# A selective scan on eight cores: B rows by DMA, both decays in PSUM, and a quarter of the C products on GpSimd

## The diff under test

- ScalarE copies all B rows of a layer to `b_rows`; the SyncE queue stores them in DRAM and, for each pair, loads two rows spread over 64 partitions each into one of three places. TensorE no longer spreads B and ScalarE no longer copies it.
- Decays go to `P_m` and `P_b` in turn.
- One ring of six buffers holds states; the product with C overwrites the state.
- For pairs 1, 5, ... 29 of a layer ScalarE copies `P_c` to `c_copy` and GpSimd forms both products. Such a pair is folded behind the next one.
- The weights of the second layer are loaded at the start and prepared in the first layer; B is dropped from `pick_w`, so two of the four second-part subtractions go. Several one-step semaphores are merged.

```diff
+RING = 6
+POOL_PAIRS = tuple(range(1, PAIRS, 4))
+def by_vector(n):
+    t, i = divmod(n + 1, UNITS)
+    full = sum(2 for j in range(PAIRS) if j not in POOL_PAIRS)
+    return t * full + sum(1 for k in range(i) if k // 2 not in POOL_PAIRS)
+def fold_order():
+    order = []
+    for j in range(PAIRS):
+        if j not in POOL_PAIRS:
+            order.append(j)
+        if j - 1 in POOL_PAIRS:
+            order.append(j - 1)
+    return order
+def folded_units(pair):
+    t, j = divmod(pair, PAIRS)
+    return t * UNITS + 2 * FOLD_ORDER.index(j) + 2
...
-        states = state[:, 0, :], state[:, 1, :], fourth[:, 0, :]
-        decays = P_m[:], fourth[:, 3, :]
+        b_slots = spare[:, 0, :], spare[:, 1, :], fourth[:, 3, :]
+        c_copy = fourth[:, 0, :]
+        ring = [prod4[:, i, :] for i in range(4)] + [state[:, i, :] for i in range(2)]
+        decays, last_decay = (P_m[:], P_b[:]), fourth[:, 3, :]
...
+                def store_b(c):
+                    sp.wait_ge(b_copied.sem, b_copied.at(t, c + 1))
+                    rows = slice(64 + 32 * c, 96 + 32 * c)
+                    sp.dma_start(b_store[t, c], b_rows[rows]).then_inc(b_written.sem, 16)
+                def load_b(j):
+                    pair, (kk, m) = t * PAIRS + j, divmod(j, MS)
+                    row = NS * (kk % 2) + m
+                    if m == 0 and kk % 2 == 0:
+                        sp.wait_ge(b_written.sem, b_written.at(t, 16 * (kk // 2 + 1)))
+                    if pair >= 3:
+                        sp.wait_ge(*driven(2 * pair - 5))
+                    states = b_store[t, kk // 2, row:row + MS + 1:MS, :]
+                    sp.dma_start(b_slots[pair % 3], states.unsqueeze(1).broadcast_to([2, DH, L])).then_inc(b_slot_in[pair % 3].sem, 16)
...
+                store_b(0)
+                spread_steps(0)
+                load_b(0)
+                spread_du(0)
+                spread_upper(0)
+                load_b(1)
+                store_b(1)
+                load_b(2)
...
             # GpSimd, behind the drives of a pair
+                        if pair % PAIRS - 2 in POOL_PAIRS:
+                            times_c_pool(pair - 2)
+                def times_c_pool(pair):
+                    pool.wait_ge(c_copied.sem, by_pool(pair))
+                    pool.wait_ge(scanned.sem, 2 * pair + 2)
+                    for n in (2 * pair, 2 * pair + 1):
+                        last = nc.gpsimd.tensor_tensor(ring[n % RING], ring[n % RING], c_copy, ALU.mult)
+                    last.then_inc(pool_multiplied.sem, 1)
...
             # VectorE
                 def scan(back, n):
-                    if n >= 3:
-                        dve.wait_ge(multiplied.sem, n - 2)
+                    if n >= RING:
+                        dve.wait_ge(summed.sem, folded_units((n - RING) // 2))
...
-                    nc.vector.tensor_tensor(prod4[:, n % 4, :], states[n % 3], P_c[:],
-                                            ALU.mult).then_inc(multiplied.sem, 1)
+                    nc.vector.tensor_tensor(ring[n % RING], ring[n % RING], P_c[:], ALU.mult).then_inc(multiplied.sem, 1)
...
-                    if n > first:
+                    if n > first and (n - 1 - first) // 2 not in POOL_PAIRS:
                         times_c(n - 1)
...
             # TensorE
+                for pair in range(first, end - 1):
+                    j = pair - first
+                    spread_c(pair + 1)
+                    if j == 2 * MS:
                         pe.wait_ge(y_out.sem, y_out.at(t, 1))
+                    if j not in POOL_PAIRS:
+                        pe.wait_ge(multiplied.sem, by_vector(2 * pair + 1))
+                        add_up(pair, 0)
+                        add_up(pair, 1)
+                    if j in SKIP_PAIRS:
+                        add_skipped(SKIP_PAIRS.index(j))
+                    elif j + 1 != 2 * MS and pair + 2 < end:
+                        hold_pace()
+                    if j - 1 in POOL_PAIRS:
+                        pe.wait_ge(pool_multiplied.sem, by_pool(pair - 1))
+                        add_up(pair - 1, 0)
+                        add_up(pair - 1, 1)
```

More of the change, by code:

```diff
@@ L49, with by_pool @@
 BLOCKS = (1, 3, 2, 0)
+RING = 6
[4 more added lines that the diff above has]
+    return t * full + sum(1 for k in range(i) if k // 2 not in POOL_PAIRS)
+def by_pool(pair):
+    t, j = divmod(pair, PAIRS)
+    return t * len(POOL_PAIRS) + sum(1 for k in POOL_PAIRS if k <= j)
+def fold_order():
[6 more added lines that the diff above has]
+    return order
+FOLD_ORDER = fold_order()
+def folded_units(pair):
+    t, j = divmod(pair, PAIRS)
+    return t * UNITS + 2 * FOLD_ORDER.index(j) + 2
 def columns(spec):
@@ L110, in flag @@
             return Flag(ctx.enter_context(nc.semaphore(name)), per)
-        EW = sb("entry_weights", [128, ENTRY_COLS])
+        EW = [sb(f"entry_weights_{i}", [128, ENTRY_COLS]) for i in range(LAYERS)]
         LW = [sb(f"layer_weights_{i}", [128, LAYER_COLS]) for i in range(LAYERS)]
@@ L117, in program @@
         pick_bc = sb("pick_bc", [128, 2 * MS, 128], F32R)
+        b_rows = sb("b_rows", [128, L])
+        b_store = nc.dram_tensor("b_store", (LAYERS, 2, 2 * NS, L), F32, kind="Internal").ap()
         def lw(layer, name, a=0, n=None):
             at, rows, cols, row0 = (ENTRY if name in ENTRY else LAYER)[name]
-            table = EW if name in ENTRY else LW[layer]
+            table = (EW if name in ENTRY else LW)[layer]
             return table[row0:row0 + rows, at + a:at + (cols if n is None else a + n)]
@@ L249, in program @@
         x_in, early_in, pick_arrived = (flag(n, 16) for n in ("x_in", "early_in", "pick_arrived"))
-        layer_in, late_in = flag("layer_in", 32), flag("late_in", 32)
-        zero_clear, pad_clear, frame_clear, w_clear = map(flag, ("zero_clear", "pad_clear", "frame_clear", "w_clear"))
+        layer_in, late_in = [flag(f"layer_in_{t}", 32) for t in range(LAYERS)], flag("late_in", 32)
+        cleared = flag("cleared", 5)
+        ZEROS, PADDED, FRAME, ONES, WEIGHTS = range(1, 6)
         rate_exp, rate_out, last_half = map(flag, ("rate_exp", "rate_out", "last_half"))
@@ L272, in program @@
         du_dve, du_pool = flag("du_dve", KD // 2), flag("du_pool", KD // 2)
-        b_mm, c_mm, b_out = (flag(n, PAIRS) for n in ("b_mm", "c_mm", "b_out"))
+        c_mm, b_slot_in = flag("c_mm", PAIRS), [flag(f"b_slot_in_{i}") for i in range(3)]
+        c_copied, pool_multiplied = flag("c_copied", len(POOL_PAIRS)), flag("pool_multiplied", len(POOL_PAIRS))
         exp_out, scanned, multiplied, summed = (flag(n, UNITS) for n in (
@@ L279, in program, with b_in @@
         first_drive, drive_out = flag("first_drive", 2), flag("drive_out", UNITS - 2)
+        def b_in(pair):
+            return b_slot_in[pair % 3].sem, 16 * (pair // 3 + 1)
         def driven(n):
@@ L304, in program @@
         n_lat, n_last = (Norm(turn, eighths) for turn in (4, 5))
-        taken, fold_mm, folded, scaled, w1_one, w1_two, x_one, x_two = (flag(n) for n in (
-            "taken", "fold_mm", "folded", "scaled", "w1_one", "w1_two", "x_one", "x_two"))
+        taken, fold_mm, folded, x_one, x_two = (flag(n) for n in ("taken", "fold_mm", "folded", "x_one", "x_two"))
+        weights_ready = flag("weights_ready", 5)
+        SPAN_ONE, SPAN_TWO, SCALED, W1_ONE, W1_TWO = range(1, 6)
         gn_neg, gn_out, gn_mean, gn_sq, gn_var, gn_rs, hid_mm, hid_out = (
@@ L364, in _, with spread_steps @@
             for t in range(LAYERS):
-                for kk in range(KD):
+                def store_b(c):
[11 more added lines that the diff above has]
+                    sp.dma_start(b_slots[pair % 3], states.unsqueeze(1).broadcast_to([2, DH, L])).then_inc(b_slot_in[pair % 3].sem, 16)
+                def spread_steps(kk):
                     g, i = t * KD + kk, kk % 2
@@ L371, in _, with spread_du @@
                         sp.dma_start(step_low[rows, i, :], delta[lower, kk, :]).then_inc(low_step.sem, 16)
+                def spread_du(kk):
+                    g, i = t * KD + kk, kk % 2
                     sp.wait_ge((du_pool if kk % 2 else du_dve).sem, g // 2 + 1)
@@ L376, in _, with spread_upper @@
                         sp.dma_start(du_low[rows, i, :], du_high[lower, i, :]).then_inc(low_du.sem, 16)
+                def spread_upper(kk):
+                    g, i = t * KD + kk, kk % 2
                     sp.wait_ge(low_step.sem, (g + 1) * 32)
@@ L380, in _ @@
                     sp.dma_start(du_high[lower, i, :], du_high[upper, i, :]).then_inc(high_du.sem, 16)
[L381 to L386, removed]
+                store_b(0)
[6 more added lines that the diff above has]
+                load_b(2)
+                for j in range(3, PAIRS):
+                    load_b(j)
+                    kk, m = divmod(j, MS)
+                    if m == MS - 1 and kk + 1 < KD:
+                        spread_steps(kk + 1)
+                        spread_du(kk + 1)
+                        spread_upper(kk + 1)
```

(163 more changed lines are left out.)

84 lines of the change are left out of this document (38 added, 46 removed).

## What the kernel has to compute

```python
def step(h, inp):
    ut, dt, bt, ct = inp
    dA = jnp.exp(dt[..., None] * A)
    h = dA * h + dt[..., None] * bt[:, :, None, :] * ut[..., None]
    y = jnp.sum(h * ct[:, :, None, :], axis=-1)
    return (h, y)
...
delta = jax.nn.softplus(dts + dt_proj_b[None, :, :, None])
out_y = _selective_scan(xs, delta, A, Bs, Cs, Ds.reshape(K, D_INNER))
```

## Where the time went without the edit

| what | before |
|---|---|
| median of 3 runs | 802.31 us (800.28 to 812.89) |
| profiled execution, span of the slowest core | 798.1 us |
| spans of the eight cores | 793.0 to 798.1 us |
| VectorE (DVE) busy | 646.0 us, 81% |
| TensorE (PE) busy | 616.2 us, 77% |
| GpSimd (POOL) busy | 429.3 us, 54% |
| ScalarE (ACT) busy | 423.5 us, 53% |

### Its profile

How to read it: one execution, slowest core, us unless ns; L and a number is a source line. 1 busy time by engine, 2 the same in 40 slices (tenths; PEclk the granted TensorE clock), 3 DMA queues, 4 the chain that set the end, 5 groups by cost and what they waited for, 6 DMA issues and landing times. The chain is left out here.

```text
span 798.1 us, 6538 instructions; the slowest of 8 cores (793.0 to 798.1 us)
## 1 busy us (share of the span) xinstructions
PE 616.2 (77%) x2311; PEld 259.1 (32%) x2311; DVE 646.0 (81%) x633; ACT 423.5 (53%) x465; POOL 429.3 (54%) x163
## 2 busy tenths in 40 slices
PE   6887876667686997775666775668898989889897
PEld 2342221122122332321221221222457854423454
DVE  1799999999999758999999999996345264598745
ACT  4665454464554176545535545441225565599952
POOL 0247999668999311789987699993104210000000
PEclk9866787876979699679968879998697989999999
DMA  9251201203000003030030030000000000000000
GB/s 275 80 134 27 53 1 27 53 0 68 12 0 1 0 0 73 6 79 1 0 79 0 1 79 0 1 0 0 1 0 1 1 1 0 1 1 1 1 1 8
DMA packets 5217, 21.31 MB, mean 27 GB/s; under 512 B 928, under 2 KB 1312, under 8 KB 4928
## 3 DMA queue, kind: packets, MB, share of 16 engines
q1 hardware_dynamic: 5184, 20.89, 10.4%
HBM read 8.17 MB, written 0.13 MB: 10 GB/s over the span
## 5 line engine op out<-in xcount | busy, mean ns | idle before, releaser
L1190 PE MATMUL P_y<-prod,shared_weights 128*64 128x512 f32 x544 | 179.5, 752 | 71.1 <-DVE prod L902 71.1
L428 POOL TENSOR_TENSOR spare<-soft,spare 128x1024 f32<-128x1024 f32 x60 | 177.2, 2972 | 29.8 <-ACT spare L584 29.8
L594 ACT ACTIVATE P_m<-lqhk,A_neg 128x1024 f32<-128x1024 f32 x64 | 71.6, 1119 | 103.3 <-DVE state L892 67.0
L428 POOL TENSOR_TENSOR nrm<-soft,spare 128x1024 f32<-128x1024 f32 x32 | 115.4, 3606 | 0.0
L584 ACT COPY spare<-P_b 128x1024 f32<-128x1024 f32 x64 | 64.8, 1012 | 80.9 <-PE P_b L1190 76.8
L428 POOL TENSOR_TENSOR fourth<-soft,spare 128x1024 f32<-128x1024 f32 x32 | 82.0, 2561 | 47.7 <-ACT spare L584 47.7
L1190 PE MATMUL P_c<-parts,pick_bc 64*128 64x512 f32 x128 | 52.7, 495 | 63.2 <-DVE prod L902 58.7
L902 DVE TENSOR_TENSOR prod<-state,P_c 128x1024 f32<-128x1024 f32 x84 | 100.1, 1192 | 0.1
L594 ACT ACTIVATE fourth<-delta,A_neg 128x1024 f32<-128x1024 f32 x64 | 73.6, 1150 | 29.5 <-DVE state L892 17.5
L1190 PEld LDWEIGHTS P_y<-prod,shared_weights 128*64 128x64 f32 x544 | 31.7, 154 | 168.8 <-DVE prod L902 131.3
L1302 PE MATMUL P_y<-shared_weights,zeros 128*64 128x512 f32 x104 | 64.4, 706 | 0.0
(11 more groups left out here) (330 smaller groups left out, 1090.0 us busy)
## 6 DMA issues: line engine op xcount, KB each, us to landing
soft<-soft SPq DMA_DIRECT2D x24, 256.0 KB, 3.0
lqhk<-delta SPq DMA_DIRECT2D x16, 256.0 KB, 3.3
shared_weights<-in_shared_w SPq DMA_DIRECT2D x1, 3892.0 KB, 22.4
delta<-delta SPq DMA_DIRECT2D x8, 256.0 KB, 4.4
entry_weights<-in_entry_w SPq DMA_DIRECT2D x2, 961.0 KB, 6.0
delta<-in_pick_w SPq DMA_DIRECT2D x1, 1024.0 KB, 11.3
pick<-in_select_w SPq DMA_DIRECT2D x1, 384.0 KB, 12.5
shared_weights<-in_shared_w SPq DMA_DIRECT2D x1, 289.0 KB, 3.8
```

The source lines that it names most:

```text
L428: nc.gpsimd.tensor_tensor(drives_of[n % 4], (du_high if dh else du_low)[:, kk % 2, :], b_all[:, pair % 2, :], ALU.mult).then_inc(drive_out ...
L594: nc.scalar.activation(decays[dh], step_high[:, kk, :] if dh else step_low[:, kk % 2, :], ACT.Exp, scale=A_neg[:, t, at:at + 1]).then_inc( ...
L1190: return nc.tensor.matmul(out[:, part], lhsT, rhs[:, part], start=start, stop=stop)
```

## Measured

The kernel now needs 35.9% more time.

The changed kernel took 1087.45 us (median of four runs, 1085.57 to 1090.63) against 801.29 us before. The ratio is 1.3585, with a 95% interval of 1.3556 to 1.3615: some 286 us slower, far outside the predicted 785 to 840 us. The ratio compares fast executions alone and so leaves out one of 812.89 us of the kernel before.

The account below looks back on a forecast made before the run. VectorE was taken to set the time, working without a gap in the scans. Per layer 28 us ring wait + 4 us first B rows - 26 us saved = +6 us, over two layers about 11 us: 813 us, range 785 to 840.

Parts of the forecast that it names:

- The step that failed: Before a layer's first drive: first B rows go to DRAM and back, two transfers like the 3.3 us ones, partly hidden, 4 us.
- The ring wait: In the scans: VectorE waits for a ring place until a GpSimd pair is folded, 4 us seven times a layer, 28 us.
- What else the change takes off VectorE: Per layer: 32 odd scans with the decay in PSUM gain about 5 us; two 1,024-column subtractions go, 2 us.
- The saving of the GpSimd products: In the scans: 16 of 64 products of 1.19 us a layer leave VectorE, 19 us; GpSimd just keeps up.
- The start of a layer: Ahead of the first drive: storing the first B rows in DRAM and loading them back, partly hidden, 4 us a layer.
- Slower by over 2%: Outcome for the whole kernel against the one before, chance 0.42; within 2% had 0.41, faster by over 2% 0.17.

## Looking back

### Why the prediction was wrong

**The main cause of the measured outcome is the access pattern of the B loads.** Each pair's 512 KB were loaded by one transfer whose outermost dimension is 2 (two rows, each spread over 64 partitions). It ran on two of the 16 DMA engines: the DMA share was 0.13 at 52 GB/s, and the drives that use the rows started once in 10.06 us for most pairs. A pair cost VectorE about 7 us before. So the loads set the pace of the scans, 32 pairs in 354.9 us against 225.6 us; some 27 us of it are six gaps in which the deltas on the same queue came late as well. With the same rows loaded as two transfers of [64, 1024] the kernel took 830.7 us instead of 1087.5; with two transfers whose outermost dimension is 2 it took 1091.6 us. The shape is worth 257 of the 286 us.

The Trainium skill says so, in "DMA: Bandwidth & Descriptors", section "Rules for kernel authors": an outermost dimension of size c below 16, such as a leading broadcast of c copies, "confines the whole DMA to at most c engines". The trace agrees, with a share of 0.13 of 16 engines where nothing but these loads ran.

- **The step that failed** is that the B transfers cost only the first of each layer, "two transfers like the 3.3 us ones on the page, partly hidden: 4 us". The prediction gave the 32 loads of a layer no price of their own. The 3.3 us were those of 256 KB transfers of 64 partitions, whose outermost dimension is 64. Their time was carried over to a transfer of another shape. The load measured 10.06 us a pair, 3 us more than VectorE needs, so nothing could hide it. The 3.3 us are this row of the kernel before (KB each, median us from issue to landing):

```profile
lqhk<-delta SPq DMA_DIRECT2D x16, 256.0 KB, 3.3
```

- **The ring wait was right, and only its sum a little off.** The prediction was that a state stays in its place in the ring of six buffers until a GpSimd pair has been folded behind the next pair, 2.9 to 6.5 us each, taken as 4 us in 14 waits, 56 us in all. With the loads split, VectorE waited 45.3 us for those folds, in 11 waits of 4.1 us in the mean. In the changed kernel itself, behind its slow loads, it was 23.3 us in 8 waits. With those pairs folded in their own turn, the waits for the folds were gone and the kernel took 796.5 instead of 830.7 us.
- **What else the change takes off VectorE was about right.** Both decays in PSUM put the odd scans at 2.28 us, against a mean of 2.40 us before (the prediction's 2.47 us was the mean of one group and not the most; single scans took up to 4.44 us). With split loads and all products on VectorE, the scans of a layer took 221.7 and 220.7 us instead of 225.6 and 226.2 us, 3.9 and 5.5 us less; the prediction had 5 us for the scans and 2 us for the subtractions.
- **The saving of the GpSimd products was too large as a net figure.** The prediction took 19 us a layer off VectorE, 38 us in all, with GpSimd products of 2.34 us; with the loads split they took 2.35 us, as forecast. With the loads split and the late folds the kernel was 27.6 us slower than with all products on VectorE (803.1 us). With the folds in turn it was 6.5 us faster (796.5 us) and not 38 us, as VectorE then waited 28.8 us for the C rows. That best of the kernels is 0.4% faster than the kernel before (800.2 us beside it).
- **The start of a layer** was put at 4 us for storing and loading the first rows. With the loads split the first scan began 5.1 us later than before. The stretch between the layers was 51.5 us on the slowest core, against 45.5 us on the slowest core before; over all cores it was 50.5 to 52.8 us against 41.1 to 42.4 us on seven of eight, so about 10 us longer. The term was too small for the second layer, where the change moved other work too; how much of it the B rows are is open.
- **Had the loads been hidden,** the predicted 813 us (785 to 840) would have met the 830.7 us of the kernel with split loads. By the slowest cores, its 29.4 us over the profiled execution before are 5.1 and 6.0 us ahead of the layers' scans, 8.3 and 4.4 us in them, and 5.5 us behind. Of the last, 3.6 us stand ahead of the first addition behind the scans, which waits 8.05 us for TensorE's folds instead of 4.42 us; the rest is open.

"Slower by over 2%" had the largest chance, 0.42, and came true, but that is luck: it stood there for the ring wait. That wait was worth 34 us once the loads were split, and the 257 us of the loads were not in the sum at all.

### What to carry to other kernels

Price every transfer that a change adds, in the steady state, against the time of the step that it feeds, and price it by a row of the same shape: two loads of the same bytes took 10 us a pair or let the scans run unhindered, by the outermost dimension alone. A low DMA share beside an engine that waits for DMA is no idle DMA system: multiply the share by 16; where loads are queued all the time, as here, that is the number of engines they run on. When a buffer is given back behind another step of the order, follow one buffer around with the durations of the rows; that sum, 56 us, held here within a quarter (45.3 us).

### What the runs showed of the hardware

A 512 KB load that reads two 4 KB rows 64 times each ran at 52 GB/s with an outermost dimension of 2. With 64 as the outermost dimension the loads took 4.2 us each from issue to landing (256 KB each, issued two by two), and GpSimd's only waits for them were the two ahead of the layers' first drives, so reading one DRAM row over and over from eight cores was not the limit. From 340 to 400 us the 4 KB packets took 159 ns in the median with two in flight, and with the loads split 268 ns with 16 to 18 in flight for over half of the time in which the engines were in use.

Other transfers on the same queue suffered with it: the 256 KB spreads of delta landed after 13.5 us in the median in the changed kernel and after 3.3 us before. With the loads split it was 4.9 us, and 8.7 us with two loads of outermost dimension 2.

GpSimd and VectorE disturbed each other when VectorE read both operands from SBUF. Before, the drives into the buffer `nrm` took 4.35 us in the median and 2.35 us at the least, and the 64 scans with the decay in SBUF took 2.28 to 4.44 us against 2.28 to 2.29 us with the decay in PSUM. After, with every decay but one a layer in PSUM, the mean of these drives was 2.34 us. With split loads and all products on VectorE, which then idled for 1 us in all of the scans, they took 2.38 us at the most. The Trainium skill names it in "GPSIMD Engine Reference", section "1. Specifications": the SBUF interfaces are shared with VectorE, with contention for instructions "with two SBUF inputs". The traces agree with these numbers.
